# Attention maxima: one VectorE reduction over 1024 columns of PSUM in place of two over 512 and a join

**Profiler page.** One profiled execution on the slowest core, in us unless ns is written; L12 is line 12 of the kernel. 1 busy time (PEld: TensorE's weight loads), 2 busy tenths in 40 slices (PEclk: granted clock), 3 DMA queues, 4 the chain that ended last, 5 costly groups with the idle time before them and its releaser, 6 DMA issues. The chain is left out here.

```text
span 12752.8 us, 110118 instructions
## 1 busy us (share of the span) xinstructions
PE 10223.5 (80%) x34979; PEld 4779.7 (37%) x35105; DVE 7109.6 (56%) x8170; ACT 4387.5 (34%) x5655; POOL 4616.9 (36%) x2514
## 2 busy tenths in 40 slices
PE   5599999999999998616666767666676766999999
PEld 4322222222222576402333333333333324666666
DVE  2344444444443221238999999999999994222222
ACT  1023323333333212104444444444444442333333
POOL 7500101000010231265777777777777671000000
PEclk5589999999999768858888888888888888999999
DMA  2210110101010001220000000000000000000000
GB/s 83 52 28 16 26 21 18 28 16 31 16 18 13 20 9 51 67 71 0 4 4 4 4 4 4 4 4 4 4 7 4 4 2 19 9 8 8 8 8 9
DMA packets 211128, 225.62 MB, mean 18 GB/s; under 512 B 29193, under 2 KB 163505, under 8 KB 210248
## 3 DMA queue, kind: packets, MB, share of 16 engines
q1 hardware_dynamic: 182008, 169.50, 6.2%
q0 software_dynamic: 28672, 50.72, 1.5%
HBM read 139.32 MB, written 88.87 MB: 18 GB/s over the span
## 5 line engine op out<-in xcount | busy, mean ns | idle before, releaser
L1910 DVE TENSOR_TENSOR_SCAN m_hb<-m_da,m_hb 128x2048 f32<-128x2048 f32 x448 | 2138.5, 4773 | 52.2 <-DVE m_hb L1902 3.3
L778 PE MATMUL a_acc<-a_pt,a_va 128*32 128x512 f32 x4096 | 2131.5, 613 | 6.4 <-DVE a_rope L687 4.4
L2017 PE MATMUL m_y<-m_hb,g_ident 128*128 128x512 f32 (+1 forms) x4096 | 2019.7, 634 | 37.4 <-DVE m_dtx L1853 33.3
L655 DVE TENSOR_REDUCE a_tops<-a_work 128x1 f32<-128x512 f32 x2048 | 1373.9, 689 | 1176.7 <-PE a_work L742 1163.5
L592 ACT ACTIVATE a_pt<-a_score 128x1024 f32<-128x1024 f32 x1024 | 1048.8, 1024 | 2389.1 <-PE a_score L769 2383.3
L1806 ACT ACTIVATE m_da<-m_dt,m_decay 128x1023 f32<-128x1023 f32 (+2 forms) x1536 | 1096.3, 781 | 910.9 <-DVE m_hb L1910 575.6
L2017 PEld LDWEIGHTS m_y<-m_hb,g_ident 128*128 128x128 f32 x4096 | 911.7, 227 | 834.7 <-issue 682.8
L1902 DVE TENSOR_TENSOR m_hb<-m_work,m_dtx 128x2048 f32<-128x2048 f32 x448 | 1022.8, 2283 | 310.5 <-PE m_work L2005 169.9
L2244 DVE SCALAR_TENSOR_TENSOR t_h<-t_down,t_comb,t_h 128x128 f32<-128x128 f32 x1024 | 288.2, 343 | 1573.1 <-PE t_down L2300 1573.1
L546 POOL TENSOR_TENSOR a_rope<-a_rope 128x1024 f32<-128x1024 f32 x32 | 75.1, 2347 | 2979.7 <-DVEq L673 2979.7
L2005 PE MATMUL m_c<-m_bc,m_pick 128*128 128x512 bf16 (+1 forms) x1009 | 324.8, 422 | 939.3 <-DVE m_hb L1915 938.5
(11 more groups left out here) (283 smaller groups left out, 12411.2 us busy)
## 6 DMA issues: line engine op xcount, KB each, us to landing
part_rows<-a_parts SPq DMA_DIRECT2D x32, 768.0 KB, 3.8
a_qs<-part_rows SPq DMA_DIRECT2D x96, 256.0 KB, 8.7
a_ks<-part_rows SPq DMA_DIRECT2D x96, 256.0 KB, 8.5
slots_x<-e_zeros SPq DMA_DIRECT2D x20, 512.0 KB, 4.8
x_rows<-slots_x SPq DMA_DIRECT2D x16, 640.0 KB
slots_y<-x_outs SPq DMA_DIRECT2D x16, 640.0 KB, 4.5
first_layer_out<-g_h SPq DMA_DIRECT2D x16, 512.0 KB, 3.3
m_hl<-first_layer_out SPq DMA_DIRECT2D x16, 512.0 KB, 4.0
```

The lines of the kernel that those rows point to most:

```text
L655: ins = nc.vector.tensor_reduce(tops[:, c, col:col + 1], work[:, cols], AX_X, ALU.max)
L778: ins = nc.tensor.matmul(acc[32 * hq:32 * hq + 32, c * HALF:(c + 1) * HALF], va[k][:, i, h, :], pt[:, s % RING, c * HALF:(c + 1) * HALF], ...
L1910: nc.vector.tensor_tensor_scan(every, da[:, r].rearrange("p d c -> p (d c)"), every, 0.0, ALU.mult, ALU.add).then_inc(s_scan, 1)
L2017: ins = nc.tensor.matmul(yps[:, d, c:c + wd], g.ident[:], hb[:, u % 2, d, at:at + wd], start=(v == 0 and m == 0), stop=(v == UNITS[s] - 1 ...
```

**Starting point.**

| | before |
|---|---|
| time, median of 3 runs | 12738.58 us (12737.57 to 12756.43) |
| span of the profiled execution | 12752.8 us |
| attention stage | about 0.5 to 4.2 ms of the span |
| TensorE (PE) busy, 1200 to 1600 us | 386.71 of 400 us, granted clock 0.98 |
| VectorE (DVE) busy, 1200 to 1600 us | 179.97 of 400 us |
| ScalarE (ACT) busy, 1200 to 1600 us | 123.47 of 400 us |
| the half-bank reduction, L655 | 2048 times, 689 ns each |
| the matmul of the maxima, L742 | 2048 times |

**Task.**

```python
q, k, v = (x @ Wqkv.T + bqkv)            # (b, 8 heads, 1024, 16) each
q, k = rope(q), rope(k)
attn = softmax(einsum('bhqd,bhkd->bhqk', q, k) * 16 ** -0.5)   # 1024 x 1024 a head
out = einsum('bhqk,bhkd->bhqd', attn, v)
return out.transpose(0, 2, 1, 3).reshape(b, n, c) @ Wproj.T + bproj
```

**Patch.** One maximum is taken over both half banks at once, after both are ready, and is written straight into `top`; it frees half 0 by the instruction and half 1 by an increment that follows once the first is seen. The tile `tops` and the join of the halves go away.

```diff
-        tops = sb("tops", [P, 2, HEADS * TPB])
...
                 if kind == "tops":
                     dve.wait_ge(s_free[0], u)
-                    dve.wait_ge(s_free[1], u)
-                    nc.vector.tensor_tensor(top[:, 0:HEADS * TPB], tops[:, 0, :], tops[:, 1, :],
-                                            ALU.max).then_inc(s_top, 1)
+                    dve.sem_inc(s_top, 1)
...
+                if kind == "max":
+                    col = use[1] * TPB + use[2]
+                    dve.wait_ge(s_ready, u * 2 + 2)
+                    nc.vector.tensor_reduce(top[:, col:col + 1], work[:], AX_X, ALU.max).then_inc(s_free[0], 1)
+                    dve.wait_ge(s_free[0], u + 1)
+                    dve.sem_inc(s_free[1], 1)
+                    return
...
-                    elif kind == "max":
-                        col = use[1] * TPB + use[2]
-                        ins = nc.vector.tensor_reduce(tops[:, c, col:col + 1], work[:, cols], AX_X, ALU.max)
```

**After the run.** New time over old: 1.0409, so slower.

| | before | after |
|---|---|---|
| median of 4 runs each | 12747.08 us | 13267.47 us |
| ratio, 95% interval | | 1.0409 [1.0394, 1.0424] |
| span of the profiled execution | 12752.8 us | 13272.9 us |
| VectorE busy, whole span | 7109.6 us | 6997.5 us |

The account below looks back on a forecast made before the run. TensorE, in order and without slack, was taken to bound the attention. Stalls of 455 us in the rows and 40 at the opening made 495, taken as 470 for overlap: 13,210 us, range 13,080 to 13,330.

Parts of the forecast that it names:

- TensorE sets the pace, and less work for VectorE brings nothing: Attention stage: VectorE's maxima mostly wait for their matmuls, 1176.7 us idle before them, so VectorE time saved does not count.
- The reduction of 1024 columns takes 1.22 us: VectorE's merged maximum: 1.22 us, estimated at 1.04 ns a column from 689 ns for 512 columns and 2287 for 2048.
- A slot with one maximum stalls 0.3 us: Rows, 32 times each: reduction ends at 1236.92, next maximum due at 1236.80; with signalling and a weight load about 0.3 us.
- Where the next user of the tile opens a slot, it stalls 0.45 us: Rows, 18 times each: one score matmul less lies before the bank's next use, so the stall is about 0.45 us.
- In a slot with two maxima, the second stalls 0.98 us: Rows, 13 slots each: the next maximum moves from 1230.94 to 1231.92 us, after the first's reduction ends at 1231.86.
- 455 us in the rows: 15 batch rows at 30 us each, from 32 x 0.3 + 18 x 0.45 + 13 x 0.98, as TensorE has no slack.
- 40 us at the opening, 2.0 us a maximum: Opening 64 maxima: matmuls, latency and reduction in sequence take about 2.0 us, against 1.38 us each before; 40 us more.
- Some stalls overlap, so 470 and not 495: Whole kernel: the summed loss of 495 us was cut to 470 because some stalls would overlap others.
- The other side: VectorE bounds the maxima, 12,575 us: All maxima: VectorE bounds, each saves 0.16 us, 160 in all, ending at 12,575 us; chance of over 0.2% faster 0.02.

**Why the prediction was right, and where its sizes were off.**

The main cause of the 520 us: TensorE, which sets the pace of the attention (busy 387 of 400 us before), has to wait for the tile of the maxima. One reduction over 1024 columns starts only after the second half is written and frees the first half only when all is read. In the rows, TensorE's waits between a maximum and the next use of the tile grew by 419 us. Moving the two matmuls of each maximum together, so that other matmuls cover the reduction, took the changed kernel from 13,267 to 12,724 us with the same reductions. That order is worth 152 us by itself (12,598 us with two reductions), so the change costs 127 us under it and 520 under the old one: 393 us are stalls that the order of the matmuls hides, or what follows from them.

- *TensorE sets the pace, and less work for VectorE brings nothing.* Right: VectorE had 112 us less to do and the kernel was 520 us slower.
- *The reduction of 1024 columns takes 1.22 us.* Measured 1.225. The Trainium skill, "VectorE: DVE Perf Modes", section "The TRN2 errata — SBUF-src ops pay a fixed extra latency per instruction", gives (N + 151) / 0.96 ns for an fp32 tensor_tensor add. An estimate by that formula is 1.224 us for 1024 columns and 0.691 for 512, and these reductions from PSUM, at 1.225 and 0.689, agree.
- *A slot with one maximum stalls 0.3 us.* Too much: it took 3.23 us and not 3.03, so 0.2. The prediction added a weight load to the wait, but the waiting matmul and its weight load start together, 0.05 us after the reduction ends (1105.26 and 1105.31).
- *Where the next user of the tile opens a slot, it stalls 0.45 us.* Measured 0.41 (1.71 and not 1.30 us after the last maximum).
- *In a slot with two maxima, the second stalls 0.98 us.* Measured 0.97. With the two maxima moved apart in these slots alone, the changed kernel took 277 us less (12,990 us). That is more than 13 x 15 x 0.97 = 189 us. Its TensorE also had half clock for 72 us less, which is worth at most 36 us; the other 52 or more were not taken apart, and fewer changeovers between kinds of matmul are a guess at them.
- *455 us in the rows* (its terms give 457). The same sum with measured sizes is 15 x (32 x 0.20 + 18 x 0.41 + 13 x 0.97) = 396 us. The rows took 438. The difference is mostly the step that was missing: behind stalls TensorE's granted clock falls to 0.50, which is 1.2 GHz, in 50 stretches and not 24, 68 us longer in all. At half speed 68 us do the work of 34, an estimate and an upper bound, as two value matmuls at half clock took 1.76 us and not twice 1.04. That makes 430 us; 8 stay open. The Trainium skill, "TensorE: Matmul & The Clock Gate", section "HAM oscillation — how this bites in real kernels", reckons the loss in the same way, as half of the throttled time.
- *40 us at the opening, 2.0 us a maximum.* The term that was mis-sized most: it took 2.35 us a maximum, 62 us in all; with the change there alone the kernel took 57 us more (12,805 against 12,749). From the first matmul of a pair to the reduction's start 1.08 us went by (641.26 to 642.34); the prediction's 2.0 us leave 0.8 for it. The granted clock was 0.50 there, and 0.52 before, where it did not set the pace: VectorE was busy 85.9 of 90 us.
- *Some stalls overlap, so 470 and not 495.* Wrong in its direction. The waits in the rows add up to 419 us, not less than the 396 of counts times sizes, so none of them was absorbed; 520 us came.
- *The other side: VectorE bounds the maxima, 12,575 us.* It did not come about. Even at the opening, where VectorE was the busy one, the change was a loss, because the single reduction leaves VectorE waiting 1.13 us for each next pair of matmuls.

The forecast of 13,210 us lay 57 us low, inside its range. The mechanism and the place of the loss were right. That the total came so near is partly luck: stalls in the rows taken 59 us too large made up for much of what was missing, which is the clock, an opening 22 us too cheap, 25 us taken off for an overlap that did not come, and about 20 us that lie in the state-space stage, whose code is the same. There the scans spanned 4845.9 us before, 4869.4 after, and 4828.9 to 4868.9 in the six experiments. The three kernels with the whole reduction in the rows have 4860 us or more, the five others 4847 or less; why was not tried, and it stays open.

The two things that the single reduction does were also tried apart, with reductions of 512 columns. With the first reduction held back until both halves were written, the kernel took 149 us more; with both halves freed only after the second reduction, 170 us more. Together they cost more than their sum, as a wait costs nothing until it is longer than the work that lies between: a slot with one maximum took 3.03 us with either, as before, and 3.23 with both.

**What to carry to other kernels.**

Merging two instructions of an engine that wasn't the bottleneck saved nothing here, and it turned a buffer of two halves into a single one. Before such a merge, take from the timeline the time from the last write of the buffer to its next use, and compare it with the latency plus the merged instruction: here 1.5 us against 0.43 + 1.23 us in most slots, and 0.7 us in those with two maxima. If the merge is wanted, first move the producers together and put other work of the bottleneck engine behind them. Try that order without the merge too: here it was the better half, 152 us faster, and the merge took 127 of them back.

**What the runs showed of the hardware.**

- Order alone changed the cost of the same matmuls. With a bf16 matmul of the maxima between the two halves of the fp32 values a slot took 3.03 us, with all four value matmuls in a row 2.81 us. The two halves use the same tile of weights; in the broken order a bf16 matmul's weights are loaded between them. Which part of the changeover takes the 0.2 us was not measured.
- TensorE's clock fell in the middle of busy work: after 5 us in which it was busy 3.55 us, with two stalls, the granted clock was 0.50 for 3.2 us. Rows of the changed kernel had 50 such stretches. With the stalls between the two maxima of a slot gone, and those of 0.2 and 0.4 us in the other places still there, they had 25, as against 24 before.
- A reduction over two banks of PSUM took 1225 ns for 1024 columns, one over a single bank 689 for 512. That is 536 ns for the second bank, and 512 columns at the 1.04 ns between the 689 and the 2287 ns of VectorE's instructions of 512 and 2048 columns are 533, so no cost at the border shows.
